# Patch embedding moved from a stage of its own into the runs of the scan stage

## The edit

The embedding stage, its transposes and the array in device memory are gone. The scan stage loads the pixels of a group of three images itself: 18 transfers a group put the rows on partitions (channel x row within the patch, 48 of them, twice: the second 48 shifted by eight columns). Of such a tile, column e of every patch is copied to lie side by side (eight copies of 96 x 429, on VectorE for the first two groups, on ScalarE for all others), and eight products of 96 rows (98 in the first, for bias and position) add up to the embedding. These products go to the PSUM tile `y_ps`, four in each of two runs, in slots 3 and 4. ScalarE reads each half out, GpSimd adds the halves into one of four `h0` tiles, which the decoder reads again. The sums over the states move to slots 6, 7 and slot 1 of the next run, and `hc` gets eight buffers in place of four. The first group's images are loaded in the setup block, and products of the first two groups are made in the first run. Not in the diff below: the copies that bring the weights in order and their eight transposes (in the setup block), the semaphores, and the loads of images of later groups, two buffers ahead.

```diff
-def embed_patches(nc, x, W, b_tok, pos, identity_ready, ident, proj_dram, stored):
...
+LAG_H = 1
+ROWS = CH * PSZ
+HALF_E = PSZ // 2
+PATCHES = G * NPATCH
...
-        h0 = sb("h0", [D, G, L])
-        h0_again = sb("h0_again", [D, G, L])
+        xg = [sb(f"xg{i}", [2 * ROWS, G, PW, PH * PSZ]) for i in range(2)]
+        xc = sb("xc", [2 * ROWS + 2, HALF_E, PATCHES])
+        w_rows = sb("w_rows", [D, CH * PSZ * PSZ])
+        w_order = sb("w_order", [D, HALF_E, 2 * ROWS])
+        w_tok = sb("w_tok", [2 * ROWS + 2, HALF_E, D])
+        h0_half = [sb(f"h0_half{i}", [D, PATCHES]) for i in range(2)]
+        h0 = [sb(f"h0_{i}", [D, G, L]) for i in range(4)]
...
-        hc = [sb(f"hc{i}", [P, 2, T]) for i in range(RING)]
+        hc = [sb(f"hc{i}", [P, 2, T]) for i in range(PAIRS)]
...
+        def load_images(sp, g):
+            i = g % 2
+            for half in range(2):
+                e0 = HALF_E * half
+                for c in range(CH):
+                    r0 = ROWS * half + PSZ * c
+                    for k in range(G):
+                        sp.dma_start(xg[i][r0:r0 + PSZ, k, :, 0:PH * PSZ - e0],
+                                     x[first_of(g) + k, c, :, e0:].rearrange("(w q) j -> q w j", q=PSZ)).then_inc(x_in[i], 16)
+        every_image = 16 * 2 * CH * G
+        columns_of = lambda t, e: t[:, :, :, :].rearrange("p g w (j e) -> p (g w j) e", e=PSZ)[:, :, e]
...
+        def copy_first(dve, g):
+            dve.wait_ge(x_in[g % 2], every_image)
+            at_least(dve, embedded, g)
+            for e in range(HALF_E):
+                nc.vector.tensor_copy(xc[0:2 * ROWS, e, :], columns_of(xg[g % 2], e)).then_inc(copied_first, 1)
+        def copy_columns(act, g, es):
+            act.wait_ge(x_in[g % 2], every_image * (g // 2 + 1))
+            for e in es:
+                act.wait_ge(embedded, 2 if g == 2 else part_of(g - 1, e // (HALF_E // 2)) + 1)
+                nc.scalar.activation(xc[0:2 * ROWS, e, :], columns_of(xg[g % 2], e), ACT.Copy).then_inc(copied, 1)
+        def embed(pe, g, half, es):
+            first, last = (0, HALF_E) if half is None else (HALF_E // 2 * half, HALF_E // 2 * (half + 1))
+            for e in es:
+                k = 2 * ROWS + 2 if e == 0 else 2 * ROWS
+                if g < 2:
+                    pe.wait_ge(copied_first, HALF_E * g + e + 1)
+                else:
+                    pe.wait_ge(copied, HALF_E * (g - 2) + e + 1)
+                ins = pe.matmul(y_ps[:, 0:PATCHES], w_tok[0:k, e, :], xc[0:k, e, :],
+                                start=(e == first), stop=(e == last - 1))
+            if es[-1] == last - 1:
+                ins.then_inc(embedded, 1)
+        def part_of(g, half):
+            return g if half is None else 2 * g - 2 + half
+        def take_embedded(act, g, half):
+            m = part_of(g, half)
+            act.wait_ge(embedded, m + 1)
+            if half is None:
+                nc.scalar.activation(patches_of(h0[g]), y_ps[:, 0:PATCHES].rearrange("d (g p) -> d g p", g=G),
+                                     ACT.Copy).then_inc(emb_read, 1)
+            else:
+                at_least(act, h0_made, g - 2)
+                nc.scalar.activation(h0_half[half][:, :], y_ps[:, 0:PATCHES], ACT.Copy).then_inc(emb_read, 1)
+        def add_halves(pool, g):
+            pool.wait_ge(emb_read, parts_done(g))
+            at_least(pool, dec_mm, g - 3)
+            halves = [t[:, :].rearrange("d (g p) -> d g p", g=G) for t in h0_half]
+            nc.gpsimd.tensor_tensor(patches_of(h0[g % 4]), halves[0], halves[1], ALU.add).then_inc(h0_made, 1)
+        def begin_y(pe, l, s, parts):
 
             at_least(pe, gelu_made, s)
+            pe.wait_ge(emb_read, parts)
...
-            at_least(pool, summed, c - RING + 1)
-            nc.gpsimd.tensor_tensor(hc[r][:, :, :], h[r][:, :, :],
+            at_least(pool, summed, c - PAIRS + 1)
+            nc.gpsimd.tensor_tensor(hc[j][:, :, :], h[r][:, :, :],
...
+        def embedded_in(r):
+            g = r // 2 + (2 if r % 2 else 1)
+            return (g, 1 - r % 2) if r and g < ngroup else None
+        COPIES = (((6, (0,)), (7, (1, 2))), ((1, (3,)), (4, (4,)), (6, (5, 6)), (7, (7,))))
+        def copied_in(r, j):
+            g = r // 2 + 2
+            return [(g, es) for slot, es in COPIES[r % 2] if slot == j and g < ngroup]
...
-                    if pairs is not None and j % 2 == 0:
-                        if j >= LAG_Y:
-                            if j == LAG_Y:
-                                begin_y(pe, pairs[0], pairs[1])
-                            sum_two(pe, pairs[1], j - LAG_Y)
-                        elif post is not None:
-                            sum_two(pe, post[1], PAIRS - LAG_Y + j)
+                    if pairs is not None and j == 6:
+                        begin_y(pe, pairs[0], pairs[1], parts_before_y(emb))
+                        sum_two(pe, pairs[1], 0)
+                    if pairs is not None and j == 7:
+                        sum_two(pe, pairs[1], 4)
+                    if post is not None and j == 1:
+                        sum_two(pe, post[1], 6)
...
+                    if pairs is not None and j == 6:
+                        sum_two(pe, pairs[1], 2)
+                    if r == 0 and j == 3:
+                        pe.wait_ge(emb_read, 1)
+                        embed(pe, 1, None, range(HALF_E))
+                    if emb is not None and j in (3, 4):
+                        if j == 3 and post is not None:
+                            pe.wait_ge(gelu_made, post[1] + 1)
+                        if r == 1 and j == 3:
+                            pe.wait_ge(emb_read, 2)
+                        first, n = HALF_E // 2 * emb[1], HALF_E // 4
+                        embed(pe, *emb, range(first + n * (j - 3), first + n * (j - 2)))
...
+                    if r == 0 and j == 5:
+                        take_embedded(act, 1, None)
+                    if emb is not None and j == 5:
+                        take_embedded(act, *emb)
...
+                    for g, es in copied_in(r, j):
+                        copy_columns(act, g, es)
...
+                if r == 0:
+                    copy_first(dve, 0)
+                    copy_first(dve, 1)
...
+                    if emb is not None and emb[1] == 1 and j == 6:
+                        add_halves(pool, emb[0])
```

More of the change, by code:

```diff
@@ L49, in wait_apart @@
     eng.wait_ge(sem, value)
-def embed_patches(nc, x, W, b_tok, pos, identity_ready, ident, proj_dram, stored):
[L59 to L214, removed]
-            def step(t, par, before):
-                for blk, nph in enumerate(NBLK):
-                    n = t * NB + blk
-                    at_least(act, acc_done, n - 1)
-                    for k in range(1, KC, 2):
-                        act.wait_ge(turned, n * KC + k + 1)
-                        nc.scalar.activation(pix[blk % 2][:, k, 0:nph * P], tp[:, (blk * KC + k) % 4, 0:nph * P],
-                                             ACT.Copy).then_inc(pix_odd, 1)
-                    if blk:
-                        take_product(n - 1, t, blk - 1, par, before)
-                    elif not isinstance(t, int) or t:
-                        take_product(n - 1, t - 1, NB - 1, 1 - par, None)
-            steps(act, step)
-            take_product(PW * NB - 1, PW - 1, NB - 1, (PW - 1) % 2, None)
-        @block.gpsimd
-        def _(pool):
-            def step(t, par, before):
-                pool.wait_ge(acc_copied, (t + 1) * NB)
-                pool.dma_start(out[t], res[par][:, :, :].rearrange("p b h -> p (b h)")).then_inc(stored[par], 16)
-            steps(pool, step)
-            pool.wait_ge(stored[0], 16 * (PW // 2 + 1))
-            pool.wait_ge(stored[1], 16 * (PW // 2))
@@ L255, with ssm_layers @@
 EXP_LN_SET = "natural_log_exp_and_others"
-def ssm_layers(nc, prm, ident, proj_dram, h1_dram, ngroup=NGROUP):
+def ssm_layers(nc, prm, ident, x, h1_dram, ngroup=NGROUP):
     with ExitStack() as ctx:
@@ L320, in ssm_layers @@
         loaded, s_pool, s_act, s_pe, s_dve = (sem(n) for n in ("loaded", "s_pool", "s_act", "s_pe", "s_dve"))
+        w_in, w_ordered, w_turned, w_made, ones_made, ones_in = (sem(n) for n in (
+            "w_in", "w_ordered", "w_turned", "w_made", "ones_made", "ones_in"))
+        x_in = [sem(f"x_in{i}") for i in range(2)]
+        first_of = lambda g: min(G * g, B - G)
+        def load_images(sp, g):
[9 more added lines that the diff above has]
+        columns_of = lambda t, e: t[:, :, :, :].rearrange("p g w (j e) -> p (g w j) e", e=PSZ)[:, :, e]
         with nc.Block() as block:
@@ L343, in _ @@
                     sp.dma_start(dst, src).then_inc(loaded, 16)
+                load_images(sp, 0)
+                sp.wait_ge(ones_made, 2)
+                sp.dma_start(w_tok[2 * ROWS + 1:2 * ROWS + 2, 0, :],
+                             prm["b_tok"].rearrange("(o d) -> o d", o=1)).then_inc(ones_in, 16)
+                for k in range(G):
```

(123 more changed lines are left out.)

5 lines of the change are left out of this document (removed).

## What the kernel has to compute

```
patches = x.reshape(B, C, 11, 16, 13, 16).transpose(0, 2, 4, 3, 5, 1).reshape(B, 143, 768)
h = concat([cls, patches @ W.T + b]) + pos_emb; h = concat([cls_tok, h])
h_in = layernorm(h)
for i in range(2):                      # N = 16 states, D = 128 channels
    dt = softplus(h_in @ W_dt[i] + b_dt[i])
    a, u = exp(dt * A), dt * h_in * (h_in @ W_B[i] + b_B[i])
    hs = scan(hs * a + u)               # over the 145 tokens
    y = gelu(sum_n(hs * C) + D_skip[i] * h_in) @ W_mix[i] + b_mix[i]
    h_in = h_in + layernorm(y)
h = h + h_in @ W_dec + b_dec
```

## Baseline

| | us |
|---|---|
| median of 3 runs | 4031.4 (4030.71 to 4040.84) |
| profiled execution | 4027.07, its span 4025.4 |
| TensorE busy | 3591.3 (89%) |
| VectorE busy | 2922.8 (73%) |
| ScalarE busy | 2536.8 (63%) |
| GpSimd busy | 2173.0 (54%) |
| mean granted TensorE clock | 0.948 of full speed |

### One profiled run, no edit

How to read it: one execution, slowest core, us unless ns; L and a number is a source line. 1 busy time by engine, 2 the same in 40 slices (tenths; PEclk the granted TensorE clock), 3 DMA queues, 4 the chain that set the end, 5 groups by cost and what they waited for, 6 DMA issues and landing times. The chain is left out here.

```text
span 4025.4 us, 82509 instructions
## 1 busy us (share of the span) xinstructions
PE 3591.3 (89%) x29335; PEld 1826.9 (45%) x29335; DVE 2922.8 (73%) x4131; ACT 2536.8 (63%) x4741; POOL 2173.0 (54%) x1574
## 2 busy tenths in 40 slices
PE   6995899999999999999999994799999999995998
PEld 4662233333332333333333331466666666664998
DVE  4543899999999999999999993244544444434665
ACT  2432778887787888887878872355555555542554
POOL 0002678888877888888788872023333333323444
PEclk9996999999999999999999995799999999977999
DMA  6531111111111111111111102111111111112332
GB/s 272 235 144 21 10 14 14 14 14 14 14 19 15 15 14 14 14 14 14 14 15 18 15 10 58 34 32 37 44 43 38 38 38 37 33 29 64 94 93 74
DMA packets 480129, 175.39 MB, mean 44 GB/s; under 512 B 403118, under 2 KB 464849, under 8 KB 475504
## 3 DMA queue, kind: packets, MB, share of 16 engines
q1 hardware_dynamic: 458976, 127.30, 15.0%
q0 software_dynamic: 14128, 38.06, 2.6%
q10 hardware_dynamic: 6624, 4.75, 0.4%
HBM read 120.32 MB, written 52.16 MB: 43 GB/s over the span
## 5 line engine op out<-in xcount | busy, mean ns | idle before, releaser
L504 POOL TENSOR_TENSOR hc<-h_ring,c_st 128x870 f32<-128x870 f32 x688 | 1286.3, 1877 | 395.6 <-DVE h_ring L496 323.3
L496 DVE TENSOR_TENSOR_SCAN h_ring<-a,dx_ps 128x870 f32<-128x870 f32 x688 | 1352.8, 1966 | 23.5
L481 ACT ACTIVATE a<-dt_ps,a_neg 128x432 f32<-128x432 f32 x1376 | 778.8, 618 | 159.4 <-PE dt_ps L440 150.2
L440 PE MATMUL dt_ps<-dt,spread 32*128 32x435 f32 x2752 | 831.8, 583 | 0.6 <-POOL dt L564 0.4
L440 PE MATMUL dx_ps<-dtx,spread 32*128 32x435 f32 x2752 | 694.0, 581 | 116.7 <-DVE h_ring L496 116.1
L489 DVE TENSOR_TENSOR dx_ps<-dx_ps,b_st 128x870 f32<-128x870 f32 x688 | 720.6, 1047 | 90.3 <-PE dx_ps L440 88.9
L1272 DVE TENSOR_REDUCE mx<-s_ps 128x4 f32<-128x580 f32 x320 | 243.8, 763 | 514.6 <-PE s_ps L1241 513.4
L440 PEld LDWEIGHTS dx_ps<-dtx,spread 32*128 32x128 f32 x2752 | 208.3, 185 | 587.5 <-DVE h_ring L496 383.1
L1347 POOL TENSOR_TENSOR oT<-o_sb,rec 128x290 f32<-128x290 f32 x128 | 99.8, 802 | 469.0 <-ACT rec L1339 469.0
L471 PE MATMUL y_ps<-hc,gather 128*32 128x435 f32 x2752 | 330.7, 553 | 16.3 <-POOL hc L504 16.3
L440 PEld LDWEIGHTS dt_ps<-dt,spread 32*128 32x128 f32 x2752 | 290.9, 185 | 101.5 <-ACT a L481 97.3
(11 more groups left out here) (289 smaller groups left out, 5925.1 us busy)
## 6 DMA issues: line engine op xcount, KB each, us to landing
slab<-in_x_dram SPq DMA_DIRECT2D x11, 4992.0 KB, 18.1
rows_c<-rows SPq DMA_DIRECT2D x152, 129.0 KB
h<-outb SPq DMA_DIRECT2D x43, 217.5 KB, 2.2
hT<-h SPq DMA_DIRECT2D x32, 290.0 KB, 3.1
h<-proj SPq DMA_DIRECT2D x129, 71.5 KB, 3.9
h_again<-proj SPq DMA_DIRECT2D x129, 71.5 KB, 3.9
proj<-res POOLq DMA_DIRECT2D x11, 832.0 KB, 12.2
hW<-h SPq DMA_DIRECT2D x32, 256.0 KB, 3.4
```

What stands on the lines that cost most here:

```text
L440: return pe.matmul(out, spread[32 * r:32 * (r + 1), q, :, :].rearrange("d e n -> d (e n)"), src[32 * r:32 * (r + 1), :], start=True, stop= ...
L481: nc.scalar.activation(a[r][:, k, :, 1:L], dt_ps[:, k, 0:T].rearrange("d (g l) -> d g l", g=G)[:, :, 1:L], ACT.Exp, scale=a_neg[:, l, 4 * ...
L496: nc.vector.tensor_tensor_scan(h[r][:, :, :].rearrange("p k t -> p (k t)"), a[r][:, :, :, :].rearrange("p k g l -> p (k g l)"), u, 0.0, AL ...
L504: nc.gpsimd.tensor_tensor(hc[r][:, :, :], h[r][:, :, :], c_st[l][:, :].rearrange("p (o t) -> p o t", o=1).broadcast_to([P, 2, T]), ALU.mul ...
```

## Measured

Change in run time: +0.93%.

The kernel after the change takes 4068.8 us (4047.9 to 4092.2, 14 runs) against 4030.3 us of the kernel before, measured beside it: ratio 1.0093, 95% interval 1.0073 to 1.0114. It is 0.9% slower; 3810 us were forecast. The profiled execution has a span of 4072.7 us against 4025.4, 47.3 us more.

What follows compares the result with a forecast made beforehand. VectorE was taken to set the scan stage's pace, 23.9 us a run, with the added work mostly hidden. 4031 - 260 gained at the start + 43 of stalls gave about 3814 us; predicted 3810 us, range 3740 to 3910.

Steps and rivals of the forecast that it cites:

- The gain: Kernel start: 319 us go without the embedding stage, about 55 and 5 us are added back, net about 260 us.
- The loss in the scan stage: Scan stage: VectorE stalls of about 0.5 us a run, 43 us over 86 runs.
- TensorE's blocks: Scan stage, one run: the blocks that must follow one another sum to about 22.5 us, under 23.9.
- The product's columns: TensorE, scan stage: eight products of 0.89 us, 7.1 us a group, 3.6 a run; dx and dt overlap makes room.
- The copies: ScalarE, scan stage: eight copies and two reads at about 0.53 us add 2.7 us a run, to 21.8 of 23.9.
- burst rule: Scan stage: VectorE holds two dx buffers, so a TensorE burst over about 3 us starves it; stalls about 0.5 us a run.
- strongest way to end slower: Scan stage: nothing overlaps, 3.6 us a run in series with VectorE, 310 us against 260 gained, about 4080; slower given 0.03.

## Looking back

### Why the prediction was wrong

The forecast was 3810 us, from 260 us gained at the start and 43 us lost in the scan stage; 4068.8 were measured.

**The gain was right in sum, by two errors that cancel.** The prediction took 319 us for the embedding stage and gave back 60 us: 55 at the start for images, copies and slow products, and 5 around the second run. The decoder's first read-out moved from 484.9 to 224.8 us, 260.1 us. But VectorE's first pair moved from 363.6 to 80.1 us, 283.5 us, so the start cost 35.5 us in place of 55; and from there to the first read-out it took 23.4 us more than before, in place of 5. That the two errors are of one size is luck.

**The loss in the scan stage was off by a factor of seven: 43 us forecast, 297 measured.** From the first to the last read-out of the decoder, the steady part, the 42 groups take 2302.5 us in place of 2005.4. The main cause is that dx reaches VectorE late: between 420 and 2300 us VectorE waits 254.9 us for TensorE's dx, against 10.1 before. That is 7.4 us a group in place of 0.3, and a group grew by 7.1 us.

The step that failed is the price of these waits. The prediction summed TensorE's blocks to 22.5 us of a run's 23.9, took the room that is left for enough, and put the stalls at 0.5 us a run. Measured are 3.5 us a run (297.1 / 84). No run measures the 22.5 us by themselves. What makes dx late was measured by building the change up piece by piece:

| kernel | steady part, us | step, us | group at full clock, us |
|---|---|---|---|
| before | 2005.4 | | 47.56 |
| before, new order of the sums, last sum in slot 2 | 2061.7 | +56.3 | 48.59 |
| after, last sum in slot 2, products 8 columns wide | 2128.6 | +66.9 | 51.05 |
| after, last sum in slot 2 | 2193.7 | +65.1 | 52.56 |
| after | 2302.5 | +108.8 | 53.40 |

The largest step is the last: one sum over the states (the last, four products), moved from slot 2 to slot 1 of the next run. With that one line put back, the whole kernel took 3969.2 us, 1.7% under the kernel before; with it, 4068.8, 0.9% above. It decides the sign of the result. But the steps do not simply add, and their sizes hang on the order in which they are taken. In this table the order of the sums is 165.1 of the 297.1 us (56.3 + 108.8) and the embedding's work 132.0. Put into the kernel before by itself, the whole new order cost 130.7 us of steady part (4179.6 against 4034.4 us of kernel), which leaves 166.4 for the work. And with the copies 8 columns wide, taken out of the changed kernel alone, the steady part fell by 138.0 us, more than by the last sum. TensorE's order, ScalarE's load and the clock act together.

**How the slot of one sum costs 109 us.** With the sum gone, TensorE has in slot 2 only spread products of 32 rows, and then waits for the gelu. Around that wait the clock falls to half for some 7 us, just as the mix product and the first products of the embedding come: 27 such stretches between 420 and 2300 us, each beginning between 0.5 us before and 1.7 us after the start of a gelu. VectorE holds dx for two pairs and can't bridge it: it waits up to 4.4 us in one piece. Within one execution, with the same instructions, groups with such a stretch take 56.2 us and those without 53.4; in 30 of the first 38 groups that makes 84 us. With the sum back in slot 2 such stretches, at another place, cost 13 us (19 of the first 38 groups, 0.7 us each). So some 70 us of the 109 are the clock's part, read from the trace; 32 us are the order itself (53.40 against 52.56 us in 38 groups at full clock), and the rest lies in the last four groups. Of the whole loss, 297 us, the clock's part is about 74 us (84 less the 10 of the kernel before) and 222 us are there at full clock (53.40 against 47.56 in 38 groups). The prediction did not look at the clock in the scan stage; its row had 0.99 there.

The Trainium skill, page "TensorE: Matmul & The Clock Gate", section "What's actually happening", says that the clock has two levels, 1.2 and 2.4 GHz, and that a monitor chooses by how busy TensorE has been recently. The trace agrees on the levels (0.50 and 1.00). The trace adds that a stretch in which TensorE is recorded busy 3.66 of 4 us, with products of 32 rows, can be followed by the fall. Whether the few rows, the wait for the gelu or the order in time brings the fall is not shown: no run changed one of them by itself. The kernel before waits for the gelu there too (0.72 us in place of 0.85 in the rows read) and has 4 such stretches.

**What the embedding work costs.** The product's columns were said to be 7.1 us of TensorE a group, hidden for the most part where dx and dt overlap. They cost 65.1 / 42 = 1.55 us a group: mostly hidden indeed, but more than the 1.0 us a group (0.5 us a run) that was forecast for everything together. The copies were a term with the wrong size: 0.53 us each was taken from a copy out of PSUM; they take 0.94, as the group of these copies between 1000 and 2000 us shows (busy us, mean ns | idle before):

```profile
L332 ACT ACTIVATE xc<-xg 96x429 f32<-96x429 f32 x144 | 131.8, 941 | 3.4 <-ACT outb L566 3.4
```

Put into the prediction's own sum, 0.94 us makes ScalarE busy 23.4 of 23.9 us a run, in place of 21.8 (an estimate from these rows). With copies 8 columns wide and nothing else touched the kernel took 3945.7 us, and groups at full clock 51.23 in place of 53.40 us. So ScalarE was not beside the path: a decay that comes late holds back the next dt product, and with it the TensorE order in which dx stands. The waits of TensorE's weight loads for a decay fell from 110.2 to 38.0 us between 420 and 2300 us when the copies were narrow. What the loads of the images cost, 0.48 of the DMA engines' time in place of 0.14, was not measured by itself.

**What the burst rule saw and missed.** The prediction had named pairs 3, 4, 6 and 7 as those where a burst of TensorE, over about 3 us, starves VectorE. The stalls are there: in the changed kernel all waits for dx in the steady part come behind these slots. Only their size was wrong, 3.5 us a run in place of 0.5. And the new order alone, with no embedding, already makes a group at full clock 48.59 us in place of 47.56.

The named strongest way to end slower, all 3.6 us a run of products in series, 4080 us, came near the measured time by luck: the columns of the products cost 65 us and not 310.

### What to carry to other kernels

- When a change moves small work on a bottleneck's neighbour to make room, price the move as its own change: here it cost about as much (131 us by itself, 165 with the work in place) as the work it made room for (132 to 166 us).
- TensorE was 91% busy here and fed a buffer of two pairs; VectorE ran out of dx before the idle 9% were used up. Go through such an engine's order slot by slot and compare each burst with what the consumer holds, not the sum of a run with its length.
- List the stretches at half clock and what stood ahead of each. Here one sum moved out of a slot cost some 70 us by the clock, and narrower products left the changed kernel with a lower clock and 42 us slower.
- Take the price of a copy from a row with the same source and the same spacing of its elements: 0.53 us was the price of another copy, 0.94 that of this one.

### What the runs showed that was not expected

- Leaving work out made the kernel slower: with embedding products of 8 columns in place of 429 it took 4110.9 us in place of 4068.8, with the clock at 0.82 in place of 0.95 between 420 and 2300 us. With the last sum in slot 2 the same edit made it faster, 3890.4 in place of 3969.2.
- A stretch at half clock costs by where it falls: 2.8 us a group in front of mix and embedding, 0.7 us (53.3 against 52.56) where it begins about 22 us behind one gelu and 5 us ahead of the next.
- A copy that reads every sixteenth fp32 column takes ScalarE 0.94 us for 96 x 429; its operations on 435 neighbouring columns in SBUF take 0.57. VectorE made eight such copies in 3.53 us, 0.44 each, 1.0 ns a column against the 1.2 ns of its product over 870 neighbouring columns (1.047 us). The Trainium skill, page "SBUF — State Buffer", section "Door 1: The DMA port swizzle", says that accesses which cross to a new line of 16 bytes each time pay a penalty, which would be four fp32 elements; ScalarE's time agrees with that, and VectorE's 0.44 us show no such penalty.
